# First attention with two VectorE operations less and its carried sums ahead of older work; identity products at both ends of a decoder kernel

## What was changed

On VectorE, `back_y` of a first-attention slot scales by `mix[:, 2:3]` (tw) in the operation that writes `yo`, in place of an operation of its own on `rz`; `back_kvm` applies 1 + exp(x) to the divisor in the operation that adds 1e-5, in place of a scaling after the reciprocal. The factor comes from one more exponential in the setup. The order within a step changes at two places: `back_pcs` of the younger slot goes ahead of `back_yT` of the older one on TensorE and ScalarE, and `back_y` of the younger ahead of `back_ylin` of the older on VectorE. On TensorE, `unread` issues identity products of 512 columns into `pY`, which nobody reads, in steps 0 to 13 (84 of them) and from step 99 on (56).

```diff
+            def unread(t, count):
+
+                if Y[-1] <= t:
+                    pe.wait_ge(s_yw, NE * NG)
+                if not X[0] <= t < Y[-1]:
+                    for _ in range(count):
+                        pe.matmul(pY[:].rearrange("p (g c) -> p g c", g=NQ), ident16[:],
+                                  ident16[:].unsqueeze(1).to_broadcast([128, NQ, 128]), start=True, stop=True)
+
...
+                if f and not (g or h or v): unread(t, 8)
+                if g or h or v: unread(t, 2)
                 if f: front_xT(f, g, h)
                 if v and not first: back_yT(v)
+                if first: back_pcs(v)
                 if last: back_yT(c)
-                if first: back_pcs(v)
...
+                if h: unread(t, 2)
                 if h: scores_T(h, 1)
...
                 expert_out_product(joined, 1)
+                if f or g: unread(t, 2)
...
+            act.activation(mix[:, 3:4], mix[:, 0:1], ACT.Exp).then_inc(s_setup_act, 1)
...
                 if f: front_xT(f)
                 if v and not first: back_yT(v)
+                if first: back_pcs(v)
                 if last: back_yT(c)
-                if first: back_pcs(v)
...
-            step(dve.tensor_scalar(mix[:, 3:4], mix[:, 2:3], -1.0, 1.0, ALU.mult, ALU.add))
+            step(dve.tensor_scalar(mix[:, 3:4], mix[:, 3:4], 1.0, None, ALU.add))
...
-                    dve.wait_ge(s_rl, na)
-
-                    dve.tensor_scalar(rz[:, i, :], rz[:, i, :], mix[:, 2:3], None, ALU.mult).then_inc(s_rzt, 1)
-                    dve.wait_ge(s_rzt, na)
-                last = dve.tensor_tensor(yo[:, i, :].rearrange("p (h d) -> p h d", h=H), oview()[:, :, 0:DH],
-                                         rz[:, i, :].unsqueeze(2).to_broadcast([128, H, DH]), ALU.mult)
+                    last = dve.scalar_tensor_tensor(out=yo[:, i, :].rearrange("p (h d) -> p h d", h=H),
+                                                    in0=oview()[:, :, 0:DH], scalar=mix[:, 2:3],
+                                                    in1=rz[:, i, :].unsqueeze(2).to_broadcast([128, H, DH]),
+                                                    op0=ALU.mult, op1=ALU.mult)
+                else:
+                    last = dve.tensor_tensor(yo[:, i, :].rearrange("p (h d) -> p h d", h=H), oview()[:, :, 0:DH],
+                                             rz[:, i, :].unsqueeze(2).to_broadcast([128, H, DH]), ALU.mult)
...
-                dve.tensor_scalar(rsum[SEG:128, :], pB[SEG:128, 128:128 + H], EPS, None, ALU.add)\
+                dve.tensor_scalar(rsum[SEG:128, :], pB[SEG:128, 128:128 + H], EPS, mix[SEG:128, 3:4], ALU.add, ALU.mult)\
                     .then_inc(s_rsum, 1)
                 dve.wait_ge(s_rsum, na + 1)
                 dve.reciprocal(rsum[SEG:128, :], rsum[SEG:128, :]).then_inc(s_lin_ev, 1)
-                dve.wait_ge(s_lin_ev, 2 * na + 1)
-                dve.tensor_scalar(rsum[SEG:128, :], rsum[SEG:128, :], mix[SEG:128, 3:4], None, ALU.mult)\
-                    .then_inc(s_lin_ev, 1)
...
+                if v: back_y(v)
                 if last: back_ylin(c)
-                if v: back_y(v)
```

More of the change, by code:

```diff
@@ L308, in decoder @@
         s_parts_of = sem("s_parts_of")
-        s_rz, s_rzt, s_yo = sem("s_rz"), sem("s_rzt"), sem("s_yo")
+        s_rz, s_yo = sem("s_rz"), sem("s_yo")
         s_rl, s_pcs, s_vp, s_kv, s_kvm, s_rsum, s_lin, s_lin_ev, s_ylin = (sem(n) for n in (
@@ L1220, in _ @@
             dve.wait_ge(s_w, 32)
-            dve.wait_ge(s_setup_act, 8)
+            dve.wait_ge(s_setup_act, 9)
             rs8 = 1.0 / float(np.sqrt(DH))
@@ L1292, in back_y @@
                 i = u % 2
-                na = n * NB + (b + 1)
                 dve.wait_ge(s_oT, k + 1)
@@ L1336, in back_ylin @@
                 na = n * NB + b
-                dve.wait_ge(s_lin_ev, 2 * na + 2)
+                dve.wait_ge(s_lin_ev, na + 1)
                 dve.wait_ge(s_lin, na + 1)
```

## What the kernel has to compute

```python
att_t = softmax(scores_t)                                   # 16 heads of 8 features
out_t = einsum('bhnm,bmhd->bhnd', att_t, v)
awc = att.reshape(b, H, r, seg, L) * exp(index_decays)      # r = 2 segments
pcs = awc.sum(axis=-2)                                      # carried sums
...
w = w / (w.sum(axis=-1, keepdims=True) + 1e-5)
kv = einsum('bhrs,bshd,bshe->brhde', w, k, v)
out_lin = einsum('brlhd,brhde->bhrle', qc, kv)
tw = sigmoid(terrace_mix)
y = tw * out_t + (1 - tw) * out_lin
```

## The kernel as it stood

| what | value |
| --- | --- |
| median of 3 runs | 1550.4 us (1550.11 to 1551.07) |
| time of the profiled execution | 1538.93 us |
| span of its profile | 1537.1 us |
| TensorE (PE) busy | 1285.7 us, 84% |
| VectorE (DVE) busy | 1054.3 us, 69% |
| ScalarE (ACT) busy | 774.3 us, 50% |
| GpSimd (POOL) busy | 678.1 us, 44% |
| mean granted TensorE clock | 0.921 of full speed |

### Profiler output for the unedited kernel

The page is one execution under the profiler, slowest core; times in us unless marked ns, Lnnn a source line. Parts: engine busy times, 40 slices in busy tenths (PEclk is TensorE's granted clock), DMA queues, the critical chain, the costliest instruction groups (busy, mean ns, idle before and its releaser), DMA issues. The chain is left out here.

```text
span 1537.1 us, 35931 instructions
## 1 busy us (share of the span) xinstructions
PE 1285.7 (84%) x13578; PEld 890.9 (58%) x13578; DVE 1054.3 (69%) x2600; ACT 774.3 (50%) x1427; POOL 678.1 (44%) x1243
## 2 busy tenths in 40 slices
PE   2877889988988988899888988889888998998673
PEld 1555556656655665566655665566556666666542
DVE  3565666677678777876778777877878777657363
ACT  1433546645555556555565556555565455434141
POOL 3543322433562347333663347333663454353432
PEclk9775789999999999999999999999999999898575
DMA  5100000100000100010000100010000000100000
GB/s 144 46 8 7 9 1 15 34 2 15 1 9 1 34 8 9 8 26 16 1 9 8 34 8 8 8 34 8 1 2 15 21 2 8 27 1 15 20 8 7
DMA packets 43290, 24.64 MB, mean 16 GB/s; under 512 B 23408, under 2 KB 42992, under 8 KB 43120
## 3 DMA queue, kind: packets, MB, share of 16 engines
q1 hardware_dynamic: 40704, 21.43, 5.4%
q10 hardware_dynamic: 2416, 0.91, 0.2%
HBM read 20.24 MB, written 2.10 MB: 15 GB/s over the span
## 5 line engine op out<-in xcount | busy, mean ns | idle before, releaser
L915 ACT ACTIVATE P<-pR 120x512 f32<-120x512 f32 (+1 forms) x384 | 208.4, 594 | 240.0 <-PE pR L601 239.5
L1285 DVE TENSOR_REDUCE smax<-sc 128x8 f32<-128x960 f32 (+1 forms) x192 | 224.8, 1171 | 3.7 <-issue 0.3
L706 PE MATMUL pY<-w,ffn_buf 128*128 128x128 f32 (+1 forms) x1536 | 212.7, 282 | 11.6 <-DVE ffn_buf L1439 11.5
L1275 DVE TENSOR_TENSOR sc<-pR,mask 128x480 f32<-128x480 f32 x256 | 155.6, 649 | 79.3 <-PE pR L570 40.8
L1108 POOL TENSOR_TENSOR rstd<-ve,half 128x1 f32<-128x1 f32 x96 | 53.9, 562 | 345.1 <-DVE ve L1363 345.1
L706 PEld LDWEIGHTS pY<-w,ffn_buf 128*128 128x128 f32 (+1 forms) x1536 | 190.0, 193 | 24.8 <-issue 17.2
L1045 POOL TENSOR_SCALAR split<-qk 128x128 f16<-128x128 f32 (+1 forms) x288 | 89.6, 336 | 199.8 <-ACT vaug L890 134.1
L900 ACT ACTIVATE splitT<-pM 128x1024 f16<-128x1024 f16 x96 | 98.5, 1026 | 72.5 <-PE pM L541 71.4
L1275 DVE TENSOR_TENSOR sc<-pR,causal 128x512 f32<-128x512 f32 x128 | 82.0, 682 | 66.8 <-PE pR L570 66.8
L1142 POOL TENSOR_TENSOR acc<-acc,ffn_buf 128x512 f32<-128x512 f32 x64 | 81.4, 1272 | 98.9 <-DVE ffn_buf L1439 97.0
L615 PE MATMUL pO<-P,vaug 120*32 120x128 f32 (+1 forms) x3072 | 118.2, 301 | 4.8 <-ACT P L915 4.6
(11 more groups left out here) (263 smaller groups left out, 2910.2 us busy)
## 6 DMA issues: line engine op xcount, KB each, us to landing
mask_twice<-in_mask SPq DMA_DIRECT2D x32, 120.0 KB, 3.2
x0T<-in_xT SPq DMA_DIRECT2D x8, 256.0 KB, 2.9
x<-in_x SPq DMA_DIRECT2D x8, 256.0 KB, 2.8
out<-yout SPq DMA_DIRECT2D x8, 256.0 KB, 2.6
ctxBT<-in_ctxT SPq DMA_DIRECT2D x8, 240.0 KB, 2.8
ctxET<-in_ctxT SPq DMA_DIRECT2D x8, 240.0 KB, 3.4
mask<-in_mask SPq DMA_DIRECT2D x8, 240.0 KB, 3.1
ffn_buf<-in_w SPq DMA_DIRECT2D x1, 1408.0 KB, 8.0
```

The costliest lines, as they stand in the source:

```text
L706: last = pe.matmul(pY[:, 128 * b:128 * b + 128], Hh[0:m, c % 4, 128 * b:128 * b + 128], w2[0:m, e, q, :], start=(q == 0 and b == 0), stop= ...
L915: act.activation(P[0:mw(st), j, :, :], bank_of("T", k, j)[0:mw(st), :].rearrange("p (g c) -> p g c", g=NQ), ACT.Exp).then_inc(s_exp, 1)
L1275: dve.tensor_tensor(sc[:, j, :, 0:m], bank_of("S", k, j)[:, 0:NQ * m].rearrange("p (g c) -> p g c", g=NQ), mask.unsqueeze(1).to_broadcast( ...
L1285: dve.tensor_reduce(smax[:, u % 2, js, :], sc[:, js, :, 0:mw(st)], AX.X, ALU.max).then_inc(s_max, 1)
```

## Timing with the edit

The kernel now needs 4.1% less time.

The changed kernel takes 1482.1 us (median of 4 runs, 1478.4 to 1492.11) against 1550.26 us (4 runs, 1544.29 to 1551.07): a ratio of 0.9585, 95% interval 0.9555 to 0.9615. That ratio is some 64 us; the difference of the two medians is 68. The profiled execution took 1481.18 us, its span is 1479.4 us.

The account below looks back on a forecast made before the run. The prediction took TensorE to bind the middle and to be less busy and slowed ahead of and behind the experts. It summed 1550.4 - 10 (front) - 4 (tail) - 7 (first attention) = 1529 us, between 1508 and 1546.

Parts of the forecast that it names:

- The removal of the rsum scaling shortens a chain with slack.: First attention: taking out the divisor's scaling shortens a chain that has slack; no gain of its own was counted.
- I count 7 us of the 30: First attention, 32 slots: shorter chain to yo and earlier carried sums save 7 us of TensorE's 18.1 and 12.3 us waits.
- With some 20 us of additions unhidden I count a net gain of 10 us: Ahead of the experts: 84 identity products hold the clock, 93.6 busy us become about 64; net gain 10 us.
- 4 us gained: Behind the experts: 56 identity products speed up the tail's products and often fill real waits; 4 us gained.
- The other side: Whole kernel: clock stays at half, additions cost 74 us, about 45 fit into waits; about 1572 us, chance 0.09 slower.

## Afterwards

### Why the prediction was wrong

The prediction was 1529 us, between 1508 and 1546; the kernel took 1482.1 us. The direction was right, the size about a third of what was measured: 21 us were counted, and the ratio of 0.9585 is some 64 us. In what follows the front is the stretch of steps 1 to 18, the middle that of steps 18 to 100 with the experts, the end what comes behind; their times are those of one profiled execution of each kernel.

The main cause of the outcome is two gains of like size. Identity products alone gave a ratio of 0.9748 (about 39 us), because they raise TensorE's clock before and behind the experts: 0.91 and 0.79 instead of 0.67 and 0.57. The first attention alone gave 0.9728 (about 42 us, where 7 were counted); of the 24.8 us that it gives in the middle, some 14.8 come from one small scaling that waited for GpSimd and is gone. Together the two changes give less than the sum. In the profiled executions 6 us of the overlap lie in front and 3 at the end; kernels without the products differ by more than that there from one to the next, so where the overlap comes from wasn't pinned down.

**"The removal of the rsum scaling shortens a chain with slack."** This is the step that failed: the term was put at nothing, by looking only at the chain behind the operation's result. But each engine takes its pieces in a fixed order, so what counts is how long the operation occupies VectorE. In the kernel before this operation on 64 x 16 numbers took 0.234 to 2.048 us, median 1.078, 26.8 us in all. The 18 of the 32 that took more than 0.7 us each ended 0.02 to 0.04 us behind a GpSimd operation that ran beside it, and where an expert's product stood behind it, TensorE waited. With this scaling alone taken out the kernel took 1528.53 us (ratio 0.9881), the middle was 14.8 us shorter, and TensorE's wait for the experts' buffer fell from 19.3 to 5.1 us. With the scaling kept and only its source moved to PSUM, it took 0.241 to 0.243 us every time and the middle was 14.3 us shorter. So the wait for GpSimd was the cost, not the operation: with 14.3 to 14.8 us in the middle it is the largest part that the prediction missed in the first attention.

The Trainium skill says of this, in "SBUF — State Buffer", Who interferes with whom, that "only the shared port pair causes contention, and it's an exclusive lock": VectorE shares the pair with GpSimd, a `tensor_scalar` can enter a mode that takes it, and the one that comes second blocks until the other's instruction is done. The trace agrees: in the kernel before the scaling took 1.25 us beside a GpSimd addition of 1.28 us, the ends 0.03 us apart, and when it read PSUM it took 0.24 us beside the same addition.

**"I count 7 us of the 30" for the chain to yo.** The term was the scaling of rz ahead of yo, together with the new order. The mechanism was right and the size a little low. Taking out both operations gave 25.2 us in the middle and the divisor's alone 14.8, which leaves 10.4 us for the scaling of rz, by difference. TensorE's wait for yo before the carried sums stayed at 12.1 us with the divisor's scaling alone out, and fell to 5.0 with both. Alone the order shortens the middle by 13.6 us (kernel 1527.62 us, ratio 0.9879) and takes the wait for yo before the carried sums from 12.2 to 5.6 us. On top of the operations it adds nothing in the middle (1144.0 against 1143.6 us): there it takes the wait for yo from 5.0 to 1.3 us, but the wait for the experts' buffer rises from 5.1 to 8.4. Whether it adds some us in front stays open, since the intervals of the two kernels overlap (0.9693 to 0.9764 with the order, 0.975 to 0.9826 without).

**"With some 20 us of additions unhidden I count a net gain of 10 us" in front.** The mechanism was right and the net too small. The products alone shortened the front by 21.4 us and cost 2.6 us ahead of it, 18.8 net. The price was about as counted: the 74 products in the front kept TensorE busy for 26.2 us, and 10.6 us of them were paid by shorter waits. What was too small was the gain: TensorE's other work in front fell by 36.9 us, from 171.3 to 134.4, where 30 were counted, and they were counted over 120 us of a front of 217. The Trainium skill, "TensorE: Matmul & The Clock Gate", Part 1, puts it that "the default state is throttled, and activity releases the throttle". The traces agree on both sides: with the products of 512 columns the clock over 40 to 160 us was 0.92 instead of 0.67, and with as many of 32 columns it stayed at 0.62.

**"4 us gained" in the tail.** This mechanism was right and its size too small: 9.9 us in the changed kernel and 12.7 with the products alone, at a clock of 0.75 and 0.79.

**The other side, 1572 us with the clock held at half by short bunches.** It didn't come about. With bunches of two products between the pieces of a step (eight at the first) the clock was 0.92 in front.

### What to carry to other kernels

Price a small operation by the spread of its durations in the trace, not by its size: when the median is several times the shortest, look at what another engine runs beside the long ones, and try to fold the operation into a neighbour or to let it read PSUM. On an engine that works in order, ask who stands behind an operation, not only who reads its result. Where TensorE runs at half its clock between waits, products that nobody reads can pay for themselves, here although less than half of their time fell into those waits; the granted clock, TensorE's idle time and the time of its other work tell whether they do.

### What the runs showed of the hardware

One scaling of 64 x 16 numbers waited for two GpSimd operations in a row: it began at 173.96 us and took 2.048 us, while a subtraction ran from 173.82 to 174.85 and the next from 174.82 to 175.97. When the scaling is gone, the wait can pass to a later operation of the same kind: in another step of the changed kernel the layer norm's 0.35 us operation took 1.11 us in its place, but there VectorE was idle for 1.59 us behind it.

Not every GpSimd operation holds VectorE up. The scaling of rz, also from SBUF to SBUF, took 0.233 to 0.238 us in all its 32 cases, and in five of them it lay wholly within a GpSimd operation of 1.82 us that scales a mask, as here in the kernel before:

```profile
431.63 1.82 POOL L1097 TENSOR_SCALAR mp<-mask_twice 128x480 f16<-128x480 f32 x1
...
432.55 0.23 DVE L1304 TENSOR_SCALAR rz<-rz,mix 128x16 f32<-128x16 f32 x1
```

The operations of GpSimd behind the 18 long scalings were all additions and subtractions of two tensors. Why the mask's operation doesn't hold VectorE up the runs don't show.

Without the wide products the ends vary. With the clock low, the profiled executions of the seven kernels without them needed 206 to 225 us for the front and 125 to 131 us for the end, although no first-attention slot lies in the end (it was 125.4 us with both operations taken out and 130.9 with one). With the wide products the two executions lie at 191 and 196 us, and at 113 and 116 us. Times of the kernels without them, and above all differences of a few us among them, are to be read with that spread in mind; the middle, at a clock of 0.99 in the kernel before, is the better measure of the first attention.
